# The order of rows in the query and key stacks of two self-attentions

### Which function is being tuned?

```python
def attention_1(x, ctx, Wq, Wk, Wv, Wo, bo, heads):     # first block: ctx is the normed x too
    q, k, v = fq_sym(x @ Wq), fq_sym(ctx @ Wk), fq_sym(ctx @ Wv)   # rounded to 8 bits with one step each
    scores = jnp.einsum('bhnd,bhmd->bhnm', q, k) * dh ** (-0.5)
    w = fq_zero(jax.nn.softmax(scores, axis=-1))         # step from the largest weight of all
    return jnp.einsum('bhnm,bhmd->bhnd', w, v) @ Wo + bo

def attention_2(x, ctx, wq, wk, wv, wo, bo, heads):      # second block, without rounding
    sim = jnp.einsum('bhid,bhjd->bhij', q, k) * scale
    return jnp.einsum('bhij,bhjd->bhid', jax.nn.softmax(sim, axis=-1), v) @ wo + bo
```

### What was edited?

`load_stack` walks the scratch with the dimension outermost and the part inside it, where it had the part outermost. Partition `first + d * r + part` of a stack now holds what partition `first + part * 16 + d` held. Query and key stacks change alike, so that each matmul sums the same products in another order of partitions. Sizes, the contiguous run of 8 KB (4 KB for the second block's queries) and the number and order of transfers stay.

```diff
     r = parts.shape[0]
-    src = parts.rearrange("r (g d a) s -> r g d (a s)", d=DH, a=GH)[:, g]
+    src = parts.rearrange("r (g d a) s -> g d r (a s)", d=DH, a=GH)[g]
     rows = stack[first * DH:(first + r) * DH, :, :].rearrange("p a s -> p (a s)")
     sp.dma_start(rows, src).then_inc(loaded, 16)
```

### What did one profiled run look like?

The page is one execution under the profiler, slowest core; times in us unless marked ns, Lnnn a source line. Parts: engine busy times, 40 slices in busy tenths (PEclk is TensorE's granted clock), DMA queues, the critical chain, the costliest instruction groups (busy, mean ns, idle before and its releaser), DMA issues. The chain is left out here.

```text
span 2804.4 us, 26517 instructions; the slowest of 8 cores (2785.5 to 2804.4 us)
## 1 busy us (share of the span) xinstructions
PE 2280.0 (81%) x8556; PEld 869.1 (31%) x8620; DVE 1878.4 (67%) x2694; ACT 1744.4 (62%) x2689; POOL 414.8 (15%) x399
## 2 busy tenths in 40 slices
PE   6998992999999999957799798885439987686797
PEld 3455771111111111111134343343023563112444
DVE  1286333999999999967799797975961113573414
ACT  1222441999999999979999898982932021443302
POOL 1011003211112150000010100002920012001001
PEclk9999996555555555579999999997569956797697
DMA  5012001011011110011111112110150002102000
GB/s 148 17 40 86 28 1 53 28 47 36 22 49 38 45 38 27 34 22 41 37 32 32 47 38 49 36 36 19 56 161 14 0 0 91 38 20 84 26 0 10
DMA packets 61412, 113.91 MB, mean 41 GB/s; under 512 B 10013, under 2 KB 45917, under 8 KB 56253
## 3 DMA queue, kind: packets, MB, share of 16 engines
q1 hardware_dynamic: 61273, 112.21, 13.3%
HBM read 78.14 MB, written 26.12 MB: 37 GB/s over the span
## 5 line engine op out<-in xcount | busy, mean ns | idle before, releaser
L946 PE MATMUL s1m_ps_rows<-s1m_mks,s1m_mqs 48*128 48x512 bf16 x1280 | 658.9, 617 | 114.3 <-DMA s1m_mks<-ints 50.3
L957 DVE TENSOR_REDUCE s1r_ntops<-s1m_ps_rows 128x1 f32<-128x1024 f32 x640 | 724.1, 1205 | 33.8 <-PE s1m_ps_rows L946 33.8
L963 ACT ACTIVATE s1m_ps_rows<-s1m_ps_rows,s1r_ntops 128x1024 f32<-128x1024 f32 x640 | 696.4, 1088 | 39.3 <-DVE s1r_ntops L957 39.3
L1307 ACT ACTIVATE s1a_w<-s1a_ps_keys 128x1024 f32<-128x1024 f32 x640 | 594.2, 1117 | 50.5 <-PE s1a_ps_keys L1218 45.6
L1322 DVE TENSOR_SCALAR s1a_wq<-s1a_w 128x1024 bf16<-128x1024 f32 x640 | 436.1, 706 | 102.2 <-ACT s1a_w L1307 99.8
L1218 PE MATMUL s1a_ps_keys<-s_arena 128*128 128x512 bf16 x1218 | 364.0, 387 | 43.1 <-ACT s1a_w L1307 25.3
L946 PEld LDWEIGHTS s1m_ps_rows<-s1m_mks,s1m_mqs 48*128 48x128 bf16 x1280 | 82.9, 108 | 689.9 <-ACT s1m_ps_rows L963 617.1
L2586 DVE TENSOR_REDUCE s2a_halves<-s2a_ps_m 128x1 f32<-128x512 f32 x160 | 102.3, 685 | 81.5 <-PE s2a_ps_m L2473 80.4
L1232 PE MATMUL s1a_ps_z<-s1a_wq,s1a_vs 128*32 128x512 bf16 x1280 | 128.7, 393 | 32.5 <-DVE s1a_zs L1328 17.3
L1218 PEld LDWEIGHTS s1a_ps_keys<-s_arena 128*128 128x128 bf16 x1280 | 91.6, 98 | 196.7 <-ACT s1a_w L1307 116.1
L963 ACT ACTIVATION_READ_ACCUMULATOR s1m_ps_rows<-s1m_ps_rows,s1r_ntops 128x1 f32 x640 | 123.3, 193 | 0.0
(11 more groups left out here) (296 smaller groups left out, 3073.4 us busy)
## 6 DMA issues: line engine op xcount, KB each, us to landing
s_arena<-ints SPq DMA_DIRECT2D x40, 384.0 KB
ints<-s1m_stage SPq DMA_DIRECT2D x12, 768.0 KB, 16.9
s1m_mqs<-ints SPq DMA_DIRECT2D x20, 384.0 KB
s1m_mks<-ints SPq DMA_DIRECT2D x20, 384.0 KB
s1x_X<-in_x_dram SPq DMA_DIRECT2D x4, 1280.0 KB, 14.9
x<-s1x_X SPq DMA_DIRECT2D x4, 1280.0 KB, 10.2
s_arena<-s1a_zs SPq DMA_DIRECT2D x80, 64.0 KB, 2.8
exps<-k1s_e SPq DMA_DIRECT2D x8, 640.0 KB, 2.9
```

What stands on the lines that cost most here:

```text
L946: last = nc.tensor.matmul(ps[:, m % 4, c * 512:(c + 1) * 512], qs[n % 2][:, h, t * P:(t + 1) * P], ks[n % 2][:, h, c * 512:(c + 1) * 512], ...
L957: dve.tensor_reduce(ntops[:, m:m + 1], ps[:, m % 4, :], AX_X, ALU.max, negate=True).then_inc(topped, 1)
L963: act.activation(ps[:, m % 4, :], ps[:, m % 4, :], ACT.Exp, bias=ntops[:, m:m + 1], accum_out=sums[:, m:m + 1]).then_inc(exped, 1)
L1307: act.activation(w[:, n % 4, :], ps_s[:, n % SB, :], ACT.Exp).then_inc(exped, 1)
```

### What were the times without the change?

| | us |
|---|---|
| device time, median of 3 | 2809.64 |
| span of the profiled execution, slowest core | 2804.4 |
| all eight cores | 2785.5 to 2804.4 |
| TensorE matmul busy | 2280.0 (81%) |
| VectorE busy | 1878.4 (67%) |
| ScalarE busy | 1744.4 (62%) |
| DMA, hardware queue, share of 16 engines | 13.3% |

### What happened to the run time?

Run time went down by 2.5%.

The kernel with the new order takes 2740.87 us (median of 5 runs, 2733.69 to 2864.24), against 2809.64 us before. The ratio is 0.9745, 95% interval 0.9722 to 0.9767; on 2809.64 us that is 2738.0 us, 71.6 us less. The ratio leaves disturbed runs out, the medians do not, which is why the two times differ.

A forecast was written before the change was run, and what follows sets the result against it. The prediction took VectorE and ScalarE to set the steady pace, with TensorE's clock at 0.50 in much of the span. Savings of 13 + 12 + 25 = 50 us off 2809.6 gave likeliest 2760 us, range 2738 to 2785.

The forecast's parts named there:

- the projection's waits: Output projection of the first self-attention waits 14.8 us for its heads' stores, queued behind a load; 12 us taken back.
- The outermost count sets the number of engines: Stack loads: three outermost rows mean three of sixteen DMA engines, about 20 GB/s each; sixteen rows spread the load over all.
- Nothing in the steady state: In steady state the change buys nothing: loads are issued a whole stack ahead, and VectorE and ScalarE set the pace.
- First pair of the row maxima: Start of the row maxima: 18 us from first load issue to TensorE's start become about 5, 13 us saved.
- The second self-attention: Waits of 7.3 us for first stacks and 24.2 us for rows of maxima behind four stacks; some 5 and 20 go.
- The way to the other side: Throttle takes back the gain, or full-width loads delay stores on every engine: time stays near 2805; within 1% given 0.12.

### Why the prediction fell short: the mechanism held, the sum was too small

The main cause of the 2.55%: a stack load of three parts ran on three of the sixteen DMA engines, and what was issued after it and also needed those three engines waited until it was through. With the dimension outermost the load runs on sixteen. Three runs show it. With the old row order but sixteen outermost rows in each transfer the kernel took 2743.8 us, ratio 0.977; with the new order cut into transfers of at most three outermost rows it took 2796.9 us, ratio 0.994. With the loads left on three engines and only the small transfers and the reload of the residual rows issued ahead of them, it took 2757.4 us, ratio 0.982. So about 70% of the gain is queueing (58 to 83% by the interval of that ratio). The rest is at the start of stages: in that last run the first pair of the row maxima still took 18.1 us on the median core, not 7.9, and the attention of the second block 14 us more than with loads on sixteen engines.

The prediction had this mechanism. The step of it that failed is the size of its second term, the projection's waits: 12 us were put down, and the pass became 28 us shorter (32 us on the median core), because a third wait and what follows each wait were not in the sum. Each step in turn:

1. **The outermost count sets the number of engines.** The prediction read this from a DMA share of 0.19 (three of sixteen) while a load ran. Right: the queue's packets rose by 1310, 13 for each of 90 loads and 14 for each of 10, one small packet for each engine that joined; and with each part loaded by a transfer of its own in the old row order the gain was there too (2743.8 us).

2. **Nothing in the steady state,** as loads are issued a whole stack ahead. Right: the row maxima run 722.4 us, 722.3 before, with twenty loads in them.

3. **First pair of the row maxima: 13 us from 18 to 5.** The place was right, the size 2 us too large: 18.7 us became 7.7 (17.2 and 7.9 on the median core). The sum took it that sixteen engines keep the 20 GB/s each that three had. They moved 168 to 209 GB/s together, 10 to 13 each.

4. **The projection's waits in the first self-attention: 12 us of 14.8.** Less than half of what came, and the main miss. ScalarE had three holes, 6.4, 8.9 and 10.1 us. The row of TensorE's waits that the sum was read from, 14.8 us in 2, named two of them; the third, 9.9 us, stood in TensorE's list as "issue" and was not counted. The pass became 28.1 us shorter, and with the new order in the loads of this pass alone the kernel took 2776.7 us, 30.6 us less than before. The holes sum to 25.3 us; the trace before also has short gaps right behind them (0.5 and 1.8, 0.5 and 1.2, 0.25 and 0.5 us), 4.6 us in all. In the windows behind the second hole the granted clock is 0.50, half speed of TensorE, where it was 1.00 before the hole. That the slower restart makes the gaps is argued from this; no run isolates it.

5. **The second self-attention: 5 + 20 of 7.3 + 24.2 us.** Both waits went to zero, 31.5 us, and the stretch became 33.0 us shorter (30.2 on the median core), so the term was 8 us too small. Where it was aimed it was right: from the first load's issue to the first matmul the stretch fell from 22.5 to 17.0 us, and from there to the first matmul that uses the placed rows, past the 19.7 us wait, from 52.8 to 33.0 us. What was missing came behind, where from the first exponential to the last it was 132.0 us and became 124.3 (on the median core 3 us less); there the other wait for placed rows (4.5 us) went, and the granted clock was 0.97, not 0.93. In the 20 us there was a second lever that the prediction did not name. Before, SyncE could not issue at all for long stretches, since a load's issue took up to 10.4 us:

```profile
2376.30 10.36 SPq L842 DMA_DIRECT2D s2a_ks<-k_parts  x1
...
2397.71 2.48 SPq L2441 DMA_DIRECT2D s2a_qs<-s2a_crows  x1
```

The rows of maxima were ready at 2388.3 and were issued 9.4 us later; the matmul that needed them started at 2413.0. After the change all 24 loads are issued in 14.1 us, the longest in 0.61, and the rows go out as soon as they are ready (2347.70, matmul at 2352.5):

```profile
2302.46 0.61 SPq L842 DMA_DIRECT2D s2a_qs<-q_parts  x1
...
2347.70 0.86 SPq L2441 DMA_DIRECT2D s2a_qs<-s2a_crows  x1
```

That the few engines' full queues held SyncE up is argued from this; no run isolates it. The Trainium skill, "DMA: Bandwidth & Descriptors", section "Queues, rings and completion order", says that each DMA engine consumes descriptors in the order of its ring, though a later one may finish its write before an earlier one. The runs agree as far as they go: with the loads as before and the placed rows issued after three stacks and not four, the 19.7 us wait became 3.2 us. They do not part the order on the engines from the late issue.

6. **The way to the other side**, the throttle taking the gain back or full-width loads delaying every store. The throttle took nothing back: the mean granted clock was 0.772 on the slowest core before and 0.775 after, 0.771 and 0.780 on the median core. That full-width loads delay the stores on every engine did happen and cost nothing that shows: a store lands after 5.3 us, 2.8 before (median), but its longest landing fell from 17.0 to 6.4 us, and the stores that the projection waited for were the late ones. With the loads on three engines and the last stores of each batch issued ahead of them, the median was 2.6 us, and the pass was no shorter for it (610 us on the median core, 607.5 with the loads on sixteen).

In sum 13 + 12 + 25 = 50 us was forecast and 11 + 28 + 33 = 72 us came (9 + 32 + 30 on the median core), with a measured 71.6 us. By the ratio that is 2738.0 us, at the very edge of the range of 2738 to 2785 and 22 us from the 2760 called likeliest. The first term was too large and the two others too small, so the sum was nearer than its worst term.

### What carries over to other kernels?

Look at the outermost dimension of both sides of every large transfer: if it is 2 or 3, a leading broadcast or a part index for instance, move a dimension of 16 outward, or issue the parts apart. A slow transfer that is off the critical path is not harmless if small ones are issued behind it on the same queue: price what stands behind it, and not only the load. When small transfers have to share a queue with loads, issue them first. And when a wait recurs at a regular place in a loop, count its places in the timeline, as the list of waits may have put one of them under another name.

### What did the runs show of the hardware?

- Sixteen engines were not five times as fast as three. The queue's packet time rose from 13.3% to 17.7% of 16 engines' span for the same bytes, so from about 5970 to 7760 us of engine time, and a load's pair went from 18.7 to 7.7 us.
- Removing one wait can expose another behind the same transfer: with the stores but not the reload moved ahead, the attention pass stayed at 639.4 us, since the reload then held it for 11.7 and 9.9 us; with the reload moved too it was 610.2 us.
- With the load in six pieces of three dimensions, on three engines, the first pair took 13.7 to 14.5 us on the eight cores, and 15.6 to 18.7 us as one transfer with the part outermost. Why was not found.
- At the start of the second block's attention SyncE took up to 10.4 us to issue one load while many stood in the queue, most of them on two or three engines; after the change, with all of them on sixteen, never over 0.61 us.
